# Column-tiled fp32 column sums, one slot for the exponentials, and fp32 without splits in the last half batch

**Trace summary.** The page is one execution under the profiler, slowest core; times in us unless marked ns, Lnnn a source line. Parts: engine busy times, 40 slices in busy tenths (PEclk is TensorE's granted clock), DMA queues, the critical chain, the costliest instruction groups (busy, mean ns, idle before and its releaser), DMA issues.

```text
span 742.7 us, 10102 instructions
## 1 busy us (share of the span) xinstructions
PE 728.3 (98%) x3330; PEld 595.0 (80%) x3330; DVE 505.9 (68%) x691; ACT 411.9 (55%) x620; POOL 231.1 (31%) x328
## 2 busy tenths in 40 slices
PE   8999999899999999999999999999999999999986
PEld 6788888687888888888888888888888888888865
DVE  6966586466365559996567557998466555997566
ACT  6865666352558744453566755445365874444365
POOL 3783452300253337000125435300025434700001
PEclk9999999999999999999999999999999999999999
DMA  6899998976698789876579778977559878967403
GB/s 227 293 376 305 378 331 297 370 244 209 192 297 267 252 245 345 262 225 195 172 210 309 254 248 260 360 220 194 166 171 294 270 250 247 297 199 221 139 1 113
DMA packets 141954, 183.93 MB, mean 248 GB/s; under 512 B 11200, under 2 KB 96720, under 8 KB 141904
## 3 DMA queue, kind: packets, MB, share of 16 engines
q1 hardware_dynamic: 137392, 181.18, 75.7%
q10 hardware_dynamic: 4352, 2.10, 1.0%
q0 software_dynamic: 160, 0.01, 0.0%
HBM read 130.82 MB, written 52.43 MB: 247 GB/s over the span
## 4 chain that ended last, share of the span: by engine, by line
PE 91%; issue 2%; DMA 2%; ACT 2%; DVE 2%; SPq 1%; POOL 0%; POOLq 0%; DVEq 0%
PE j L906 10%; PE j L905 10%; PE j L904 10%; PE hA L904 7%; PE hA L906 7%; PE hA L905 7%; PE hF L904 6%; PE hF L906 6%; PE hF L905 6%; PE y L904 4%; PE y L906 4%; PE y L905 4%; PE y L1067 2%; DMA w2c<-w2r 1%; DMA x1T<-in_x 1%
## 5 line engine op out<-in xcount | busy, mean ns | idle before, releaser
L1191 ACT ACTIVATE xch<-h 128x1024 fp32r<-128x1024 f32 x84 | 88.7, 1060 | 103.2 <-PE j L906 99.7
L906 PE MATMUL j<-xch,w1c 128*128 128x512 f32 x340 | 132.5, 390 | 0.0
L904 PE MATMUL j<-xch,w1c 128*128 128x512 f32 x340 | 132.4, 389 | 0.0
L905 PE MATMUL j<-xcl,w1c 128*128 128x512 f32 x340 | 132.4, 389 | 0.0
L1609 DVE TENSOR_TENSOR xcl<-h,xch 128x1024 fp32r<-128x1024 f32 x84 | 105.2, 1256 | 24.8 <-ACT xch L1191 24.7
L760 POOL TENSOR_TENSOR exS<-exS 128x128 f32<-128x128 f32 x32 | 20.6, 644 | 298.7 <-DMA exS<-in_experts_w 265.3
L904 PE MATMUL hA<-xch,w1c 128*128 128x512 f32 x224 | 89.2, 398 | 2.4 <-DVE xcl L1609 1.7
L906 PE MATMUL hA<-xch,w1c 128*128 128x512 f32 x224 | 87.5, 391 | 0.0
L905 PE MATMUL hA<-xcl,w1c 128*128 128x512 f32 x224 | 87.3, 390 | 0.0
L904 PE MATMUL hF<-xch,w1c 128*128 128x512 f32 x218 | 86.7, 398 | 0.2 <-issue 0.2
L906 PE MATMUL hF<-xch,w1c 128*128 128x512 f32 x218 | 85.2, 391 | 0.0
(11 more groups left out here) (329 smaller groups left out, 1379.8 us busy)
## 6 DMA issues: line engine op xcount, KB each, us to landing
w1c<-w1s SPq DMA_DIRECT2D x168, 256.0 KB, 4.1
w1c<-exs SPq DMA_DIRECT2D x120, 256.0 KB, 3.3
exs<-exo SPq DMA_DIRECT2D x32, 640.0 KB, 4.1
w1c<-w2k SPq DMA_DIRECT2D x48, 256.0 KB, 3.1
x1T<-in_x SPq DMA_DIRECT2D x36, 256.0 KB, 5.0
w1s<-w1c SPq DMA_DIRECT2D x8, 768.0 KB, 5.0
out_x<-stageh SPq DMA_DIRECT2D x24, 256.0 KB, 4.1
stageh<-in_fc_w SPq DMA_DIRECT2D x8, 512.0 KB, 6.3
```

Source lines behind the costliest of these rows:

```text
L904: nc.tensor.matmul(ps, ah, bh, start=first, stop=False, skip_group_check=onto)
L905: nc.tensor.matmul(ps, ah, bl, start=False, stop=False, skip_group_check=onto)
L906: return nc.tensor.matmul(ps, al, bh, start=False, stop=last, skip_group_check=onto)
L1191: return nc.scalar.activation(out_, in_, ACT.Copy)
```

**Old kernel.**

- median of three runs: 745.09 us (744.84 to 747.31)
- the profiled execution's own time: 744.4 us
- its span in the profile: 742.7 us
- PE (TensorE) busy: 728.3 us, 98%
- DVE (VectorE) busy: 505.9 us, 68%
- ACT (ScalarE) busy: 411.9 us, 55%
- POOL (GpSimd) busy: 231.1 us, 31%
- granted TensorE clock over the span: 1.0
- chain that ended last: PE 91%, issue 2%, DMA 2%, ACT 2%, DVE 2%

**Task.**

```python
h  = gelu(x @ fc1_w.T + fc1_b)                       # 512 -> 2048
x  = x + concat([h @ fc2_w.T + fc2_b, h @ experts_w[e[b]].T + experts_b[e[b]]])
s  = tanh(x @ W1 + b1) @ v                           # one score for each row
# row j sees rows l <= j, l >= j or l != j, by the batch's type
p  = softmax(where(mask, s[None, :], -1e30))
x  = x + (p @ x) / count(mask)
```

**Patch.** The job "sums" multiplies unsplit fp32 rows with fp32 weights E4 that are 32 columns wide, one column group of the array for each of four blocks; ScalarE writes the unsplit rows into free blocks of h as well. A column of factors, pick, scales rows of Bs and Ws, so that the low parts are made over all 128 partitions. The masks are laid out to suit this. In the slots the stats-to-rd jobs move forward: mT from 11 to 10, the broadcasts and exponentials from 13 to 11, sums from 15 to 13, rd and the second expPW from 18 to 16, the pooling from 19 to 18. The rows of batch 0's first half are transposed in slots 2 to 4 of batch 1. In the last half batch the rows and P are not split: own parts are one fp32 product each, and the tiles 2 and 3 of x1 are multiplied in fp32. The orders of the tail change with it.

```diff
-           7: [("attn",)], 8: [("xn", 0), ("xn", 1)], 10: [("xn", 2), ("xn", 3)], 12: [("score",)]}
+           7: [("attn",)], 9: [("score",)]}
...
+SLOT_0 = {2: [("xn", 0), ("xn", 1)], 3: [("xn", 2)], 4: [("xn", 3)]}
...
-        9: [("stats",)], 11: [("mT",)],
-        13: [("bc", 0), ("bc", 1), ("expE",), ("expB",), ("expM",), ("scan",), ("expPW", 0)], 15: [("sums",), ("total",)],
-        16: [("den",)], 18: [("rd", 0, BC), ("rd", BC, CH), ("expPW", 1)], **{19 + c: [("pool", c)] for c in range(CH)}}
+                9: [("stats",)],
+        10: [("mT",)], 11: [("bc", 0), ("bc", 1), ("expE",), ("expB",), ("expM",), ("scan",), ("expPW", 0)], 13: [("sums",), ("total",)],
+        14: [("den",)], 16: [("rd", 0, BC), ("rd", BC, CH), ("expPW", 1)], **{18 + c: [("pool", c)] for c in range(CH)}}
...
-TAIL_ACT = [("x1", 1), ("x1", 2),
-    ("xn", 0), ("attn",), ("xn", 1), ("xn", 2), ("full", 0), ("xn", 3), ("expE",), ("expS",), ("expF",), ("expD",),
-    ("full", 1), ("expP", 0), ("hiP", 0), ("expG",), ("expO",), ("expW", 0), ("hiW", 0), ("sums",), ("expP", 1), ("hiP", 1),
-    ("full", 2), ("full", 3), ("expW", 1), ("hiW", 1)] + [("row", c) for c in SHARED_ROWS]
-TAIL_DVE = [("evac", 0), ("evac", 1), ("x1", 1), ("x1", 2), ("xn", 0),
-            ("score",), ("stats",), ("xn", 1), ("xn", 2), ("expE",), ("bc", 0), ("bc", 1), ("xn", 3), ("scan",), ("loP", 0),
-            ("loW", 0), ("total",), ("den",), ("sums",), ("rd", 0, CH), ("pool", 0), ("loP", 1), ("pool", 1), ("pool", 2),
-            ("pool", 3), ("loW", 1)] + [("pool", c) for c in range(BC, CH)]
+TAIL_ACT = [("attn",), ("xn", 0), ("xn", 1), ("xn", 2), ("xn", 3), ("expE",), ("expS",), ("expF",), ("expD",), ("expG",), ("expO",),
+    ("expP", 0), ("sums",), ("expW", 0), ("hiW", 0), ("expP", 1), ("expW", 1), ("hiW", 1)] + [("row", c) for c in SHARED_ROWS]
+TAIL_DVE = [("evac", 0), ("evac", 1), ("score",), ("stats",), ("bc", 0), ("scan",), ("bc", 1), ("total",), ("den",), ("sums",),
+            ("loW", 0), ("rd", 0, CH), ("pool", 0), ("pool", 1), ("pool", 2), ("loW", 1), ("pool", 3)] + [("pool", c) for c in range(BC, CH)]
...
+                    if T == 2 * NB - 1 and dc >= 2:
+
+                        pe.wait_ge(ysum, x1_ready(b - 1, t, dc))
+                        last = nc.tensor.matmul(bank[:, :], W1f[:, dc, :], x1T[:, t, dc, :], start=False, stop=dc == DC - 1)
+                        continue
...
+                    nc.tensor.matmul(bank_of(*key)[:, :], Pf[:, c * P:(c + 1) * P], xfull[:, c, :], start=True, stop=False)
+                    return
                 pe.wait_ge(Plo, b * 2 + (c // BC - 1))
                 three(bank_of(*key)[:, :], Ph[:, c, :], Pl[:, c, :], xnh[:, c, :], xnl[:, c, :], True, False)
...
-                        nc.tensor.matmul(bank[:, :], E4[:, c, :], xnh[:, c, :], start=(c == 0), stop=False)
-                        last = nc.tensor.matmul(bank[:, :], E4[:, c, :], xnl[:, c, :], start=False, stop=(c == CH - 1))
...
+                        for j in range(GROUPS):
+                            c = GROUPS * m + j
+                            row = xfull[:, c, :] if b == NB else row_of(c)
+                            last = nc.tensor.matmul(bank[32 * j:32 * j + 32, :], E4[:, c, :], row, start=m == 0, stop=m == 1,
+                                                    tile_position=(0, 32 * j))
...
                     last = hi(xnh[:, c, :], bank[:, :])
...
+                        last = hi(row_of(c), bank[:, :])
                     last.then_inc(xnhi, 1)
...
-                    hi(Bs[:, :], bank[:, :]).then_inc(sumhi, 1)
+                    if b == 1:
+                        act.wait_ge(pick_done, 1)
+
+                    nc.scalar.activation(Bs[:, :], bank[:, :], ACT.Copy, scale=pick[:, 2:3]).then_inc(sumhi, 1)
...
                 elif task[0] == "xn":
+                    if a == NB - 1:
+                        return
                     c = t * CT + task[1]
                     dve.wait_ge(xnhi, T * CT + (task[1] + 1))
                     lo(xnl[:, c, :], bank[:, :], xnh[:, c, :]).then_inc(used, 1)
...
-                    lo(Bs[32:64, :], bank[32:64, :], Bs[32:64, :]).then_inc(used, 1)
+                    low_rows(Bs[:, :], bank[:, :], 0).then_inc(used, 1)
```

More of the change, by code:

```diff
@@ L109 @@
 SLOT_H = {25: 0, 26: 1, 27: 2}
-POOL_SLOT = {0: [("masks",)], 3: [("ex", 0)], 5: [("ex", 1)], 7: [("ex", 2)], 9: [("ex", 3)], 11: [("sums1",), ("ex", 4)],
-             13: [("ex", 5)], 14: [("sums2",)], 15: [("ex", 6)], 17: [("ex", 7)]}
-POOL_ROWS = {20 + c: c for c in range(CH)}
+POOL_SLOT = {0: [("masks",)], 3: [("ex", 0)], 5: [("ex", 1)], 7: [("ex", 2)], 9: [("ex", 3)], 10: [("sums1",)], 11: [("ex", 4)],
+             12: [("sums2",)], 13: [("ex", 5)], 15: [("ex", 6)], 17: [("ex", 7)]}
+POOL_ROWS = {19 + c: c for c in range(CH)}
 SW_SIDE = {1: [("t", 1, 3)], 4: [("t", 2, 0)], 5: [("t", 2, 1)], 6: [("t", 2, 2), ("evac", P1)], 7: [("t", 2, 3)],
@@ L124 @@
 T_ORDER = [t[1:] for t in [("t", 1, k) for k in range(QUADS - 1)] + [t for _, ts in sorted(SW_SIDE.items()) for t in ts] if t[0] == "t"]
[L126 to L130, removed]
+TAIL_BANKS = [2, 0, 1, 5, 3, 4, 6, 7, 0, 5, 6, 6, 2, 1, 7, 0, 5, 3, 4, 6]
@@ L132 @@
+TAIL_ORDER = [("attn",), ("xn", 0), ("xn", 1), ("score",), ("xn", 2), ("xn", 3), ("stats",), ("bc", 0), ("bc", 1),
+              ("sums",), ("total",), ("den",), ("rd", 0, CH)] + [("pool", c) for c in range(CH)]
+OWN_BEFORE = {("rd", 0, CH): range(2), ("pool", 0): [2], ("pool", 2): [3], ("pool", BC): [4, 5], ("pool", BC + 1): [6], ("pool", BC + 2): [7]}
 SHARED_ROWS = (5,)
 SENT = (0, 1, 2, 3, 4, 6, 5, 7)
-TAIL_ACT = [("x1", 1), ("x1", 2),
-    ("xn", 0), ("attn",), ("xn", 1), ("xn", 2), ("full", 0), ("xn", 3), ("expE",), ("expS",), ("expF",), ("expD",),
-    ("full", 1), ("expP", 0), ("hiP", 0), ("expG",), ("expO",), ("expW", 0), ("hiW", 0), ("sums",), ("expP", 1), ("hiP", 1),
-    ("full", 2), ("full", 3), ("expW", 1), ("hiW", 1)] + [("row", c) for c in SHARED_ROWS]
@@ L169, in job_table @@
         for s in range(QUADS * BLOCKS):
-            jobs = [(b - 1, "u", task) for task in (SLOT_U.get(s, []) if b > 1 else [])]
+            jobs = [(b - 1, "u", task) for task in slot_u(b, s)]
             for key in jobs + [(b, "p", task) for task in SLOT.get(s, [])]:
@@ L245, in splits_of_x1 @@
 def splits_of_x1(T, oc):
-    return 2 * T + (max(oc, 1) if T == 2 * NB - 1 else oc // 2 + 1)
+    return 2 * T + oc // 2 + 1
 def chunks(j, k):
@@ L303, in build @@
         W1h, W1l = sb("W1h", [P, DC, A], f32r), sb("W1l", [P, DC, A], f32r)
-        E4f = sb("E4", [P, CH * (P + 1)], f32r)
-        E4 = E4f[:, 0:CH * P].rearrange("p (c n) -> p c n", n=P)
+        E4f = sb("E4", [P, 2 * (P + GROUPS)])
+        E4 = E4f[:, 0:CH * 32].rearrange("p (c n) -> p c n", n=32)
         Bs = sb("Bs", [P, D], f32r)
@@ L334, in build @@
         rd = sb("rd", [P, CH])
+        pick = sb("pick", [P, 4])
         Pf = x1T[:, 0, 0:2, :].rearrange("p a n -> p (a n)")
@@ L358, in build @@
         b12h, b12l = xnl[:, 0:2, :], xnl[:, 2:4, :]
-        W1raw = over("Ws", "W1raw", [P, TT])
+        W1raw = sb("W1raw", [P, TT])
+        W1f = W1raw[:, :].rearrange("p (c a) -> p c a", a=A)
         ex_at = [("h", 24), ("h", 28), ("xnl", 0), ("x1T", 0)]
@@ L369, in build @@
         th = [th2[:, 0, :], th2[:, 1, :]]
-        groups = E4f[:, :].rearrange("p (c n) -> p c n", n=P + 1)
-        x1h, x1l = [xnh[:, :CT, :], hr[:, 4, :, :]], [xnl[:, :CT, :], hr[:, 5, :, :]]
+        groups = E4f[:, :].rearrange("p (m q) -> p m q", q=P + GROUPS)[:, :, 0:P].rearrange("p m (j n) -> p m j n", n=32)
+        Ef2 = Ef[:, :].rearrange("p (m j) -> p m j", j=GROUPS)
+        x1h, x1l = [xnh[:, :CT, :], hr[:, 2, :, :]], [xnl[:, :CT, :], hr[:, 3, :, :]]
+        ROWS_AT = 4
         x1he = xch[:, T1:T1 + 2, :, :].rearrange("p a k n -> p (a k) n")
@@ L416, in build @@
         exp_done = sem("exp_done")
-        Ehi, Elo = sem("Ehi"), sem("Elo")
+        Ehi = sem("Ehi")
         P_in, PWhi, Plo, Wlo = sem("P_in"), sem("PWhi"), sem("Plo"), sem("Wlo")
@@ L421, in build @@
         sumhi = sem("sumhi")
+        pick_in, pick_sum, pick_done = sem("pick_in"), sem("pick_sum"), sem("pick_done")
         scaled, shared_row = sem("scaled"), sem("shared_row")
         eye_done, masked = sem("eye_done"), sem("masked")
-        rd_done, row_sum, xfull_done = sem("rd_done"), sem("row_sum"), sem("xfull_done")
+        rd_done, row_sum = sem("rd_done"), sem("row_sum")
         NCHAIN, DIAG, BOTH, MAX, EF = 11, 2, 3, 9, 10
@@ L467, in one_of, with row_of @@
             return ap[bass.ds(b, 1)]
+        def row_of(c):
+            return h[:, ROWS_AT + c // CT, c % CT, :]
         def x1_split(b, place, t):
@@ L473, in x1_split, with row_copied @@
             return x1h[t], x1l[t], X1_AT if t else range(OC)
+        def row_copied(eng, c):
+            wait_used(eng, *((NB - 1, "u", ("xn", c)) if c < CT else (NB, "p", ("xn", c - CT))))
         block = ctx.enter_context(nc.Block())
@@ L651, in later @@
```

(128 more changed lines are left out.)

6 lines of the change are left out of this document (2 added, 4 removed).

**Estimate beforehand.** TensorE, busy 98% of the span, was taken to bound the loop; in the last half batch the engines hand one tile along. 745.1 - 2.1 (loop) - 3.4 (tail) = 739.6 us, range 736.2 to 743.2.

**Outcome.** New time over old: 1.0066, so slower.

| | before | after |
|---|---|---|
| median | 745.16 us (744.10 to 747.31, 7 runs) | 750.04 us (748.74 to 752.89, 7 runs) |
| ratio | 1 | 1.0066 (1.0048 to 1.0085) |
| the profiled execution's own time | 744.4 us | 750.04 us |
| span | 742.7 us | 748.3 us |

A forecast was written before the change was run, and what follows sets the result against it.

The forecast's parts named there:

- The sums: Loop over batches: eight fp32 products, two rounds of four, take 1.9 us in place of 3.63, removing 1.7 us a batch.
- The tail: Last half batch: earlier additions, shorter sums and no splits of P, less dearer fp32 products, move the end forward 3.4 us.
- What the move costs TensorE: Loop, product P1 of slot 14: TensorE waits 1.0 us a batch for ScalarE and VectorE, giving back 3.0 us.
- The start: Part of the kernel before the loop's first scores: the prediction gave no term for it.
- The strongest way to the other side: Loop: exponentials in slot 11 make TensorE wait 4 us in each of three batches, about 748.6 us; chance of slower 0.05.

**Why the prediction was wrong.**

The main cause of the slower kernel is the move of the attention jobs one or two slots forward in the loop: broadcasts and exponentials from slot 13 to 11, sums from 15 to 13, the second half's jobs from 18 to 16. The change gave 750.04 us against 745.16. With the products, copies and tail of the change kept and only these jobs put back, the kernel took 739.84 us against 746.36 of the kernel before on the same chip. (Its sums read the high parts of the rows, as the copies are overwritten by then. That alone, together with leaving out the copies, gave 749.42 with the jobs where the change has them.) With nothing but the move made in the kernel before, it took 757.51 against 745.78.

- **The sums.** Eight fp32 products in four column groups were to take about 1.9 us in place of 3.63, and to remove 1.7 us a batch. They took 1.85 us. With the jobs in their old slots the loop became 4.6 us shorter, 1.5 a batch, as 0.2 us a batch are lost at the edges of the sums. Right, and a little high.
- **The tail.** It was to shorten by 3.4 us (VectorE's additions free of row splits, shorter sums, no splits of P, against dearer fp32 products). From the last scores of the loop to the end of the span it went from 36.8 to 32.7 us, 4.1 less: 2.2 up to the tail's own scores, where 2.0 were forecast, and 1.9 behind them, where 1.4 were. Right in kind and a little low.
- **What the move costs TensorE: this is the step that failed.** The forecast let TensorE wait 1.0 us a batch, at P1 of slot 14 alone, and gave back 3.0 us of the loop's gain. The mechanism named there was real and its idle time nearly right: VectorE's additions stood behind splits that wait for ScalarE's exponentials, 0.9, 0.9 and 1.7 us. But everything else that the move does was put at nothing, without a reason. The loop gave back 12.2 us (504.8 in place of 492.5 with the jobs put back). The second expPW, moved from slot 18 to 16, passed in front of the additions that P2 of slot 19 needs (0.35, 1.4 and 0.6 us). TensorE waited four times for weight tiles and once for ScalarE, 3.1 us. And each of these eleven waits cost about 0.25 us beyond its idle time, some 2.7 us in all. With the 9.1 us of idle time that is 11.8 of the 12.2 us.
- **The start.** It was put at nothing, silently, and took 2.1 us more in the trace of the kernel after. In three other kernels with the changed start and full clock up to that mark it took 2.1, 3.9 and 4.2 us more than in the kernel before. The change has GpSimd build more constants there. With a quarter of them built later the median stayed at 750.02 us, so the cause of this part is open. What of it the move of batch 0's transposes causes was not tried.
- **The strongest way to the other side.** It said that TensorE waits 4 us a batch for the exponentials in slot 11, 748.6 us. The measured loss of the loop, 4.1 us a batch, fits its size. Its mechanism accounts for less: at P1 of slot 14 the waits were 3.5 us in three batches, some 4 with what they cost beyond the idle time. That the total came out so near is in part luck. Its chance was too low: 0.05 for slower went with 9.3 us of need against 8.3 us of cover. In batch 3 it was 10.3 (from the broadcasts at 580.58 us to the end of the addition at 590.91) against 8.5 (to 589.1, where P1 could have started), so a small error in an estimate decided.

The loss has no single place. Letting VectorE make the splits behind the next additions cut TensorE's waits for its additions from 6.0 to 0.9 us, and the loop gained 4.0 of 12.2 us. Putting only the jobs from slot 16 on back gained 2.6, or some 4.2 with the clock at its full rate throughout. Putting every job back gained 12.2. How the 12.2 us divide among VectorE's, ScalarE's and SyncE's queues is not settled; that they come from the move is.

**What to carry to other kernels.**

When a job is moved in a program in which every engine runs its queue in order, look at what stands directly behind it on each engine and how soon the busiest engine wants that, and do so for every moved job, the DMA queue included. A busy share of 55 or 67% says nothing of this: here a move that added no work cost 11.7 us in a kernel whose TensorE had been without a wait in the loop. Price a new wait by more than its idle time (here some 0.25 us more for each), and when a change bundles a cheaper product with a new schedule, judge the two apart.

**What the runs showed of the hardware.**

Column groups pay almost in full with fp32 at 512 columns. In the tail of the kernel after two plain fp32 products with 128 columns of weights took 1.80 us from their first to the next job (the first row's start to the second's):

```profile
734.56 1.96 PE L1086 MATMUL y<-h,x1T 128*128 128x512 f32 x4
...
736.36 0.28 PE L1173 MATMUL hF<-sel,m 128*128 128x8 f32 x2
```

Eight of them would take 7.2 us, and the eight products of the sums, four groups side by side, took 1.85: a factor of 3.9. (Two others in that tail, from 723.33 to 725.04 us, took 1.71, which makes it 3.7.) The Trainium skill, page "TensorE: Matmul & The Clock Gate", section "Part 3: Packing small matmuls — row/col tiling", has a measured speedup of 2.38 for three column tiles of 32 columns at N = 512; four tiles here, in fp32, come closer to the number of tiles than that.
